# One accumulator bank instead of two and a ring of four score banks instead of three in a two-stage causal attention

## The chip, the cores and the metric

The kernel runs on one core of a Trainium2 chip. The metric is the device time of one execution in microseconds (us). The time of the kernel before is the median of three runs; one further execution was taken with the hardware profiler.

## The reference, cut to what matters

The program is a two-layer block network on x of shape (2, 1024, 512): in each layer a normalisation, an attention, a second normalisation and a feed-forward part. The change touches the attention of both layers, which has 16 heads of width 32 and 1024 tokens in each of the two batch entries:

```python
scores = einsum('bhsl,bhtl->bhst', q_lat, c) * scale
scores = where(tril, scores, -inf)
w = softmax(scores, axis=-1)
oh = einsum('bhst,bhtd->bhsd', w, v)
```

The second layer writes the same thing with other names. Both layers call the same function attention() once, so the change acts on two stages of the program.

## The kernel before

Names of the engines: PE is TensorE (matrix products), PEld its weight loads, DVE is VectorE, ACT is ScalarE, POOL is GpSimd, SP is SyncE (it issues DMAs here).

**Items.** One attention stage has 16 items, one for each index i from 0 to 7 and p in 0, 1; the program numbers them n = 2i + p. An item is two heads of one batch entry over 1024 queries and 1024 keys. It is walked in 12 steps (STEPS): four key blocks of 128 for the first half of the queries (c = 0, 512 columns), then eight for the second half (c = 1). PE takes the steps in six pairs h = 0 to 5.

**Three kinds of products on PE.** score1 (L929) gives scores with the queries on the partitions; DVE takes the row maxima of them (L1073 where the diagonal mask is needed, L1077 where not). score2 (L964) gives the scores with the keys on the partitions, and ACT takes the exponential of them (L1037) into the tiles pt. pv (L954) multiplies pt by the values and adds into an accumulator bank; behind the last pv of a half, ACT copies the bank into the tile res (store, L1023), and two DMAs per head take it on from there. Besides these, turn (L937) transposes the negated maxima, and ACT copies the result into the fourth row group of qs (rows, L1015), so that score2 subtracts the maxima inside the product.

**Run ahead.** The row maxima of an item are made while the item before is worked on. Of its 24 score1 units, 21 are issued in the item before: 5, 5, 5 and 6 of them in the pairs h = 2, 3, 4 and 5 (AHEAD). The other three come first in the item itself. Where the pair before had units as well, they are interleaved with the four score2 of the pair; where more units are left than score2, or in h = 2, they are issued one behind the other. Behind them come turn (in h = 1 and 4) and the four pv matmul pairs of the pair before. In this text the 21 units are called u0 to u20.

**Banks.** The eight PSUM banks are shared out by L789: three for score1 and turn (PS1: 0, 1, 7), three for score2 (PS2: 2, 3, 4), two for pv (POD: 5 for the first half of the queries, 6 for the second). PS1 is a ring: ring_order() writes out the order of all units and turns, each takes the next bank, and bank_free() makes PE wait until the one RING places earlier has been read, by DVE for a unit (s_max) and by ACT for a turn (s_row). RING is 3.

**Accumulators.** The first pv of a half (tb == 0) waits for s_od, the count of ACT's copies. In item n it waits for 2n + c - 1 copies, which means that the copy of the same half of the item before is over. ACT's order of work is written out in item() (L1025): the copy of the second half of the item before stands behind the exponentials of step 1, the copy of the first half behind those of step 5.

**Other work of the stage.** DVE also divides a finished half by its sums (share, L1161 and L1165) once per item from the third item on, between its own three units and u0. POOL splits the operands of the next i into high and low parts (L847, L853), masks the diagonal tiles (L863) and copies values. SP copies the split operands into qs and ks by 12 DMAs per item (stack, L813), behind the last score2 of the item that used these tiles before; PE waits for them ahead of u0 (L980).

Of the kernel before, what the change touches and what calls it, by code (L numbers as in the profile page):

```python
# [746 lines left out]
TURN_OWN, TURN_NEXT = 1, 4  # L747
PTS = 4
LAG = 2
RING = 3  # L750


def pair_units(n, h, last):
# [16 lines left out]
def attention(nc, ctx, t, sem, psum, q_all, k_all, v_all, stack_at, name, o_lo, o_hi, ld):  # L770
# [15 lines left out]
    raw = t.at(f"{name}_raw", [P, 2, N_S1], F32, TAIL + 44)  # L786
    neg = t.at(f"{name}_negmax", [P, 2, 4, HP], F32, TAIL + 44.25)
    res = [t.at(f"{name}_res{p}", [P, S], F32, TAIL + 44.5 + 4 * p) for p in range(2)]
    PS1, PS2, POD = (psum[0], psum[1], psum[7]), psum[2:5], psum[5:7]  # L789
    s_st = [sem(f"{name}_stack{p}") for p in range(2)]  # L790
    s_res, s_inv, s_div, s_ohi, s_olo = ld.s_res, ld.s_inv, ld.s_div, ld.s_ohi, ld.s_olo
    (s_seen, s_split, s_ve, s_init, s_s1, s_max, s_nm, s_mt, s_row, s_s2, s_exp, s_sel, s_pv, s_od, s_nch) = (sem(f"{name}_{n}") for n in (
# [11 lines left out]
    with nc.Block() as block:  # L804
# [106 lines left out]
        @block.tensor  # L911
        def _(pe):
            def bank_free(n, what):

                j = PLACE[n, what] - RING
                if j >= 0:
                    m, before = ORDER[j]
                    if before in ("turn0", "turn1"):
                        pe.wait_ge(s_row, 2 * m + int(before == "turn1") + 1)
                    else:  # L920
                        pe.wait_ge(s_max, N_S1 * m + before + 1)

            def score1(n, u):

                units = S1_UNITS[0] + S1_UNITS[1]
                q, c, a = units[u]
                cols = min(QC, (q + 1) * P - c * QC)
                bank_free(n, u)
                nc.tensor.matmul(bank(n, u)[:, 0:cols], qs[n % 2][0:3 * HD, a, q * P:(q + 1) * P],  # L929
                                 ks[n % 2][0:3 * HD, a, c * QC:c * QC + cols], start=True, stop=True).then_inc(s_s1, 1)  # L930

            def turn(n, hf):

                pe.wait_ge(s_nm, 2 * n + hf + 1)
                bank_free(n, f"turn{hf}")
                for q in range(4):
                    mm = nc.tensor.transpose(bank(n, f"turn{hf}")[:, q * P:(q + 1) * P],  # L937
                                             nm[hf][:, q, :, :].rearrange("p a c -> p (a c)"), t.ident)
                mm.then_inc(s_mt, 1)

            def pv(i, p, s):
                c, tb = STEPS[s]
                at = max(0, tb * P - c * QC)
                if tb == 0:
                    if c == 0:
                        pe.wait_ge(s_ve, item_base(i, p, 1) + 1)
                    if not (isinstance(i, int) and i == 0 and p == 0):
                        pe.wait_ge(s_od, item_base(i, p, 2) + c - 1)
                if DIAG[s]:
                    pe.wait_ge(s_sel, item_base(i, p, NDIAG) + sum(DIAG[:s]) + 1)  # L950
                else:
                    pe.wait_ge(s_exp, item_base(i, p, N_S2) + HP * s + HP)
                for a in range(HP):
                    mm = nc.tensor.matmul(POD[c][64 * a:64 * a + 64, at:QC], ve[p][:, tb, a, :],  # L954
                                          pt[s % PTS][:, a, at:QC], start=(tb == 0), stop=(tb == 4 * c + 3))
                mm.then_inc(s_pv, 1)

            def score2(i, p, s, a):
                c, tb = STEPS[s]
                at = max(0, tb * P - c * QC)  # L960
                u = HP * s + a
                if u >= 3 or not (isinstance(i, int) and i == 0 and p == 0):
                    pe.wait_ge(s_exp, item_base(i, p, N_S2) + u - 2)
                nc.tensor.matmul(PS2[u % 3][:, at:QC], ks[p][:, a, tb * P:(tb + 1) * P],  # L964
                                 qs[p][:, a, c * QC + at:(c + 1) * QC], start=True, stop=True).then_inc(s_s2, 1)

            def item(i, p, prev, nxt):
                n = 2 * i + p
                for h in range(PAIRS):
                    c, tb = STEPS[2 * h]  # L970
                    if tb == 0:
                        pe.wait_ge(s_row, 2 * n + c + 1)
                    ahead = pair_units(n, h, 2 * NI - 1)
                    for s in (2 * h, 2 * h + 1):
                        for a in range(HP):
                            score2(i, p, s, a)
                            if ahead and AHEAD[h - 1]:
                                score1(*ahead.pop(0))
                    if nxt is not None and AHEAD[h] and not AHEAD[h - 1]:
                        pe.wait_ge(s_st[nxt[1]], nxt[0] * (16 * DMAS) + 16 * DMAS)  # L980
                    for m, u in ahead:
                        score1(m, u)
                    if h == TURN_OWN:
                        turn(n, 1)
                    if nxt is not None and h == TURN_NEXT:
                        turn(n + 1, 0)
                    for s in (2 * h - LAG, 2 * h + 1 - LAG):
                        if s >= 0:
                            pv(i, p, s)
                        elif prev is not None:  # L990
                            pv(*prev, NSTEP + s)

            pe.wait_ge(s_init, 6)
            pe.wait_ge(s_st[0], 16 * DMAS)
            for u in range(N_AHEAD):
                score1(0, u)
            turn(0, 0)

            def body(i, first, last):
                item(i, 0, None if first else (i - 1, 1), (i, 1))  # L1000
                item(i, 1, (i, 0), None if last else (i + 1, 0))

            body(0, True, False)
            for i in range(1, NI - 1):
                body(i, False, False)
            body(NI - 1, False, True)
            for s in range(NSTEP - LAG, NSTEP):
                pv(NI - 1, 1, s)

        @block.scalar  # L1010
        def _(act):
            def rows(i, p, hf):
                act.wait_ge(s_mt, item_base(i, p, 2) + hf + 1)
                for a in range(HP):
                    ins = nc.scalar.activation(qs[p][3 * HD:P, a, hf * QC:(hf + 1) * QC],  # L1015
                                               bank(2 * i + p, f"turn{hf}")[64 + HD * a:64 + HD * a + HD, :], ACT.Copy)
                ins.then_inc(s_row, 1)

            def store(i, p, c):
                act.wait_ge(s_pv, item_base(i, p, NSTEP) + (4, 12)[c])  # L1020
                if c == 0 and not (isinstance(i, int) and i == 0):
                    act.wait_ge(s_res[p], i * 64)
                nc.scalar.activation(res[p][:, c * QC:(c + 1) * QC], POD[c][:, :], ACT.Copy).then_inc(s_od, 1)  # L1023

            def item(i, p, prev, nxt):  # L1025
                for s, (c, tb) in enumerate(STEPS):
                    at = max(0, tb * P - c * QC)
                    if s == 9 and p == 0 and i >= 2:
                        ld.high_part(nc.scalar, i - 2, 1)
                    if s == 9 and p == 1 and i >= 1:  # L1030
                        ld.high_part(nc.scalar, i - 1, 0)
                    if s >= PTS or prev is not None:
                        act.wait_ge(s_pv, item_base(i, p, NSTEP) + s - PTS + 1)
                    for a in range(HP):
                        u = HP * s + a
                        act.wait_ge(s_s2, item_base(i, p, N_S2) + u + 1)
                        nc.scalar.activation(pt[s % PTS][:, a, at:QC], PS2[u % 3][:, at:QC],  # L1037
                                             ACT.Exp).then_inc(s_exp, 1)
                    if s == 1 and prev is not None:
                        store(*prev, 1)  # L1040
                    if s == 2 * TURN_OWN + 1:
                        rows(i, p, 1)
                    if s == 3 + LAG:
                        store(i, p, 0)
                    if nxt is not None and s == 2 * TURN_NEXT + 1:
                        rows(*nxt, 0)

            for x, hi in ((q_all, qh), (k_all, kh)):
                nc.scalar.activation(hi[:, :], x[:, 0, :], ACT.Copy).then_inc(s_split, 1)
            rows(0, 0, 0)  # L1050

            def body(i, first, last):
                item(i, 0, None if first else (i - 1, 1), (i, 1))
                item(i, 1, (i, 0), None if last else (i + 1, 0))

            body(0, True, False)
            for i in range(1, NI - 1):
                body(i, False, False)
            body(NI - 1, False, True)
            store(NI - 1, 1, 1)  # L1060
# [1212 lines left out]
```

## Time and profile before

| | us |
|---|---|
| median of 3 runs | 2170.91 |
| lowest, highest | 2170.59, 2171.13 |
| the profiled execution | 2168.07 |
| its span, first to last instruction | 2166.3 |
| first score2 of the first attention stage | 181.38 |
| first score2 of its last item | 534.99 |
| first score2 of the second attention stage | 1146.10 |
| first score2 of its last item | 1500.66 |

The profiled execution ran 2.84 us less than the median. The two stages of attention, 16 items each, take about a third of the span. Within them an item usually takes 22.9 to 23.2 us, and a few take up to 26.1 us.

### The profile page before, as it was taken

The page shows a single profiled execution, that of the slowest core. Times are in us where ns is not written, and L with a number is a line of the kernel's source. Part 1 is how long each engine was busy: PE and PEld are TensorE (multiplying, and loading weights), DVE is VectorE, ACT ScalarE, POOL GpSimd, SP SyncE. Part 2 cuts the span into 40 slices and gives each one's busy share as a digit, 9 for nine tenths or more (in the row PEclk, how much of TensorE's full clock was granted, in tenths as well). Part 3 has the DMA queues.
Part 4 walks back from the last instruction along what each step waited for, and adds up shares of the span by engine and source line. Part 5 has one row for each costly group of instructions (what it writes and reads, how often), then busy time and mean ns, then how long its engine had stood idle before and what let it go on. Part 6 is the DMA issues. An engine that isn't in the chain of part 4 may idle for free. (4 is left out here: it accounts for less than half of the span.)

```text
span 2166.3 us, 26155 instructions
## 1 busy us (share of the span) xinstructions
PE 1919.6 (89%) x8776; PEld 1332.7 (62%) x8776; DVE 1250.5 (58%) x2679; ACT 799.1 (37%) x1524; POOL 475.8 (22%) x624
## 2 busy tenths in 40 slices
PE   6978999999865999669979999999859999999996
PEld 4564544545655777437855554544738888888885
DVE  5565677777685444365335677777654444544443
ACT  2144556555152555232005556566042121221110
POOL 0002233442322333100002334331401111111111
PEclk9987999999986999889988999999989999999998
DMA  7103334334452566771022443342430000000002
GB/s 290 44 12 87 79 88 102 84 80 105 167 204 102 189 213 205 284 293 36 1 50 48 103 93 78 88 105 71 170 136 1 30 30 30 15 15 29 30 1 78
DMA packets 67244, 209.21 MB, mean 97 GB/s; under 512 B 13744, under 2 KB 14384, under 8 KB 62256
## 3 DMA queue, kind: packets, MB, share of 16 engines
q1 hardware_dynamic: 60880, 187.18, 28.5%
q0 software_dynamic: 6240, 20.45, 2.9%
q8 instruction: 68, 1.11, 0.2%
q14 instruction: 56, 0.46, 0.1%
HBM read 105.09 MB, written 35.39 MB: 65 GB/s over the span
## 5 line engine op out<-in xcount | busy, mean ns | idle before, releaser
L1037 ACT ACTIVATE at_pt<-bank 128x512 f32<-128x512 f32 (+3 forms) x768 | 324.6, 496 | 240.2 <-PE bank L964 239.4
L1073 DVE CUSTOM_DVE_ANT_0 bank<-bank,neg_row 128x128 f32<-128x128 f32 (+3 forms) x512 | 242.1, 513 | 160.9 <-PE bank L929 160.6
L929 PE MATMUL bank<-at_ks,at_qs 96*128 96x512 f32 (+3 forms) x768 | 266.0, 389 | 52.9 <-DMA at_ks<-at_kh 32.4
L954 PE MATMUL bank<-at_pt,at_ve 128*64 128x512 f32 (+3 forms) x1536 | 295.0, 506 | 0.0
L964 PE MATMUL bank<-at_qs,at_ks 128*128 128x512 f32 (+3 forms) x768 | 269.9, 391 | 28.2 <-ACT at_pt L1037 25.6
L964 PEld LDWEIGHTS bank<-at_qs,at_ks 128*128 128x128 f32 x768 | 141.2, 194 | 173.6 <-issue 75.3
L863 POOL TENSOR_SCALAR_AFFINE_SELECT at_pt<-at_pt 128x256 f32<-128x256 f32 x256 | 104.1, 406 | 521.4 <-ACT at_pt L1037 519.3
L929 PEld LDWEIGHTS bank<-at_ks,at_qs 96*128 96x128 f32 x768 | 149.3, 199 | 104.1 <-issue 32.7
L1882 PE MATMUL bank<-h_l1b_hi,ffn_whi 128*128 128x512 f32 x512 | 200.0, 391 | 9.8 <-DVE h_l1b_lo L2010 9.8
L1882 PE MATMUL bank<-h_l1b_lo,ffn_whi 128*128 128x512 f32 x512 | 199.9, 390 | 0.0
L1882 PE MATMUL bank<-h_l1b_hi,ffn_wlo 128*128 128x512 f32 x512 | 199.7, 390 | 0.0
L1077 DVE TENSOR_REDUCE at_raw<-bank 128x1 f32<-128x512 f32 x256 | 167.6, 686 | 49.0 <-PE bank L929 45.7
L2022 POOL TENSOR_TENSOR ffn_hidlo<-ffn_hid,ffn_hidhi 128x512 fp32r<-128x512 f32 x64 | 82.6, 1290 | 485.5 <-ACT ffn_hidhi L1931 485.5
L1927 ACT ACTIVATE ffn_act<-bank 128x512 f32<-128x512 f32 x64 | 38.3, 599 | 368.4 <-PE bank L1882 368.4
L954 PEld LDWEIGHTS bank<-at_pt,at_ve 128*64 128x64 f32 x1536 | 94.8, 138 | 126.7 <-issue 96.6
L1964 DVE TENSOR_TENSOR ffn_hid<-ffn_act,bank 128x512 f32<-128x512 f32 x64 | 44.0, 688 | 205.9 <-ACT ffn_act L1927 205.9
L1882 PEld LDWEIGHTS bank<-h_l1b_hi,ffn_whi 128*128 128x128 f32 x512 | 96.5, 188 | 30.2 <-issue 10.0
L1882 PEld LDWEIGHTS bank<-h_l1b_hi,ffn_wlo 128*128 128x128 f32 x512 | 96.5, 189 | 20.1
L1882 PEld LDWEIGHTS bank<-h_l1b_lo,ffn_whi 128*128 128x128 f32 x512 | 96.5, 189 | 20.0
L1980 DVE TENSOR_TENSOR ffn_tmp<-bank,gate 128x512 f32<-128x512 f32 x128 | 79.5, 684 | 48.7 <-PE bank L1897 48.7
L1161 DVE RECIPROCAL k_l<-k_l 128x256 f32<-128x256 f32 x64 | 107.4, 1719 | 0.0
L1712 DVE TENSOR_TENSOR moe_wolo<-moe_wo,moe_wohi 128x1024 fp32r<-128x1024 f32 x39 | 47.8, 1226 | 94.2 <-ACT moe_wohi L1591 94.2
(315 smaller groups left out, 3452.8 us busy)
## 6 DMA issues: line engine op xcount, KB each, us to landing
moe_wo<-in_L_ffn_wo SPq DMA_DIRECT2D x39, 512.0 KB, 4.1
at_qs<-at_qh SPq DMA_DIRECT2D x128, 128.0 KB, 2.3
at_ks<-at_kh SPq DMA_DIRECT2D x128, 128.0 KB, 2.3
wmod<-in_L_wmod SPq DMA_DIRECT2D x12, 1024.0 KB, 11.6
at_ks<-at_kl SPq DMA_DIRECT2D x64, 128.0 KB, 2.3
at_qs<-at_ql SPq DMA_DIRECT2D x64, 128.0 KB, 2.3
k_l<-at_res SPq DMA_DIRECT2D x64, 128.0 KB, 2.4
moe_wi<-in_L_ffn_wi SPq DMA_DIRECT2D x8, 1024.0 KB, 7.9
```

The lines of the kernel that those rows point to most:

```text
L863: nc.gpsimd.affine_select(here, here, pattern=[[0, HP], [1, P]], compare_op=ALU.is_ge, fill=0.0, base=0, channel_multiplier=-1).then_inc(s ...
L929: nc.tensor.matmul(bank(n, u)[:, 0:cols], qs[n % 2][0:3 * HD, a, q * P:(q + 1) * P], ks[n % 2][0:3 * HD, a, c * QC:c * QC + cols], start=T ...
L954: mm = nc.tensor.matmul(POD[c][64 * a:64 * a + 64, at:QC], ve[p][:, tb, a, :], pt[s % PTS][:, a, at:QC], start=(tb == 0), stop=(tb == 4 * ...
L964: nc.tensor.matmul(PS2[u % 3][:, at:QC], ks[p][:, a, tb * P:(tb + 1) * P], qs[p][:, a, c * QC + at:(c + 1) * QC], start=True, stop=True).t ...
L1037: nc.scalar.activation(pt[s % PTS][:, a, at:QC], PS2[u % 3][:, at:QC], ACT.Exp).then_inc(s_exp, 1)
L1073: nc.vector.tensor_tensor_reduce(out=here, in0=here, in1=t.neg_row[:, QC - n:QC], scale=-1.0, scalar=3e38, op0=ALU.add, op1=ALU.min, accum ...
L1077: nc.vector.tensor_reduce(raw[:, p, u:u + 1], here, AX.X, ALU.max, negate=True).then_inc(s_max, 1)
L1161: dve.reciprocal(self.den[:, i, part], self.den[:, i, part]).then_inc(self.s_inv, 1)
L1712: tt(wo_lo[j % 3][:, :, :].rearrange("p c d -> p (c d)"), wo_raw[j % 3][:, :], wo_hi[j % 3][:, :, :].rearrange("p c d -> p (c d)").bitcast ...
L1882: mm = nc.tensor.matmul(bank[c][:, :], w[:, k, col], z[:, T, k, :], start=(k == 0 and r == 0), stop=(k == KC - 1 and r == 2))
L1980: nc.vector.tensor_tensor(tmp[:, sub, :], ACC[sub][:, :], t.gate[:, layer, 1, T // NH, :], ALU.mult).then_inc(s_tmp, 1)
L2022: nc.gpsimd.tensor_tensor(hid_lo[c][:, :], hid[c][:, :], hid_hi[c][:, :].bitcast(F32), ALU.subtract).then_inc(s_lo, 1)
```

## The change

Both halves of an item now use bank 5 as accumulator. The first pv of a half waits for one copy more than before: in item n for 2n + c copies, so that the copy of the half just before is over, whichever half that was. Bank 6 becomes the fourth bank of the score1 ring, and RING is 4, so that a unit or a turn waits for the one four places earlier. Nothing is computed otherwise, and no instruction is added on the engines.

```diff
-RING = 3
+RING = 4
...
-    PS1, PS2, POD = (psum[0], psum[1], psum[7]), psum[2:5], psum[5:7]
+    PS1, PS2, POD = (psum[0], psum[1], psum[7], psum[6]), psum[2:5], psum[5]
...
                 if tb == 0:
                     if c == 0:
                         pe.wait_ge(s_ve, item_base(i, p, 1) + 1)
-                    if not (isinstance(i, int) and i == 0 and p == 0):
-                        pe.wait_ge(s_od, item_base(i, p, 2) + c - 1)
+                    if i or p or c:
+                        pe.wait_ge(s_od, item_base(i, p, 2) + c)
...
-                    mm = nc.tensor.matmul(POD[c][64 * a:64 * a + 64, at:QC], ve[p][:, tb, a, :],
+                    mm = nc.tensor.matmul(POD[64 * a:64 * a + 64, at:QC], ve[p][:, tb, a, :],
                                           pt[s % PTS][:, a, at:QC], start=(tb == 0), stop=(tb == 4 * c + 3))
...
-                nc.scalar.activation(res[p][:, c * QC:(c + 1) * QC], POD[c][:, :], ACT.Copy).then_inc(s_od, 1)
+                nc.scalar.activation(res[p][:, c * QC:(c + 1) * QC], POD[:, :], ACT.Copy).then_inc(s_od, 1)
```

## Rows read from the trace of the kernel before

**Rows 1.** The page: busy time of each engine, share of the span, instructions.

```profile
PE 1919.6 (89%) x8776; PEld 1332.7 (62%) x8776; DVE 1250.5 (58%) x2679; ACT 799.1 (37%) x1524; POOL 475.8 (22%) x624
```

**Rows 2.** Busy time in one item: stretch, length, engines, clock, DMA share, GB/s.

```profile
348.42:371.36 22.94, 21.55 (x107) 11.57 (x105) 17.44 (x49) 13.87 (x31) 5.18 (x11) 1.00 0.40 92
```

**Rows 3.** PE's waits over both attention stages: us in total, times, longest.

```profile
PE bank L929 <- DVE at_raw L1073: 10.7, 30, 1.2
...
PE bank L937 <- DVE at_raw L1077: 5.9, 30, 0.2
PE bank L929 <- DVE at_raw L1077: 5.2, 31, 0.5
```

**Rows 4.** Timeline of PE in that item: start, us, instruction, idle and releaser.

```profile
356.62 0.38 PE L929 MATMUL bank<-at_ks,at_qs 96*128 96x256 f32 x1 [0.17 <-DVE at_raw L1073]
356.87 0.44 PE L929 MATMUL bank<-at_ks,at_qs 96*128 96x384 f32 x1
...
359.49 0.40 PE L964 MATMUL bank<-at_qs,at_ks 128*128 128x512 f32 x1
359.73 0.40 PE L929 MATMUL bank<-at_ks,at_qs 96*128 96x512 f32 x1
360.08 0.49 PE L929 MATMUL bank<-at_ks,at_qs 96*128 96x512 f32 x1
...
364.13 0.28 PE L929 MATMUL bank<-at_ks,at_qs 96*128 96x256 f32 x1
364.60 0.30 PE L937 MATMUL bank<-const,at_nm 128*128 128x128 f32 x1 [0.20 <-DVE at_raw L1077]
...
367.25 0.28 PE L929 MATMUL bank<-at_ks,at_qs 96*128 96x256 f32 x1
367.37 0.29 PE L964 MATMUL bank<-at_qs,at_ks 128*128 128x256 f32 x1
...
368.68 0.45 PE L929 MATMUL bank<-at_ks,at_qs 96*128 96x384 f32 x1
369.27 0.50 PE L929 MATMUL bank<-at_ks,at_qs 96*128 96x512 f32 x1 [0.15 <-DVE at_raw L1077]
```

**Rows 5.** Timeline of DVE in the same item: the maxima of u16 and u17.

```profile
367.93 1.29 DVE L1077 TENSOR_REDUCE at_raw<-bank 128x1 f32<-128x512 f32 x2
```

**Rows 6.** Timelines of ACT and PE: a copy, and the next half's first pv.

```profile
351.06 0.60 ACT L1023 ACTIVATE at_res<-bank 128x512 f32<-128x512 f32 x1 [0.19 <-PE bank L954]
...
352.70 0.65 PE L954 MATMUL bank<-at_pt,at_ve 128*64 128x512 f32 x2
```

**Rows 7.** A stack's last two DMA issues, u0 behind them, and times to landing.

```profile
397.84 1.22 SPq L813 DMA_DIRECT2D at_ks<-at_kh  x2
...
402.11 0.51 PE L929 MATMUL bank<-at_ks,at_qs 96*128 96x128 f32 x3
...
DMA to landing us min/median/max: 2.3/2.4/3.8
```

**Rows 8.** Timelines of DVE, POOL and PE where the division runs late, and undisturbed.

```profile
282.78 2.21 DVE L1165 TENSOR_TENSOR h_l0a<-h_l0a,k_l 128x256 f32<-128x256 f32 x2
...
355.06 0.69 DVE L1165 TENSOR_TENSOR h_l0a<-h_l0a,k_l 128x256 f32<-128x256 f32 x2
...
282.50 1.04 POOL L847 CAST at_qh<-h_l0a 128x1024 fp32r<-128x1024 f32 x1 [0.90 <-issue]
...
285.31 0.39 PE L929 MATMUL bank<-at_ks,at_qs 96*128 96x256 f32 x1 [1.15 <-DVE at_raw L1073]
```

**Rows 9.** The clock behind that stall, and the first score2 of three items.

```profile
285.00:289.00 4.00, 3.69 (x14) 2.40 (x15) 2.10 (x11) 1.09 (x2) 2.38 (x2) 0.58 0.00 0
...
276.14 0.50 PE L964 MATMUL bank<-at_qs,at_ks 128*128 128x512 f32 x1
...
301.53 0.50 PE L964 MATMUL bank<-at_qs,at_ks 128*128 128x512 f32 x1
...
324.50 0.50 PE L964 MATMUL bank<-at_qs,at_ks 128*128 128x512 f32 x1
```

## The prediction, made before the kernel was run

> **What bounds the kernel now.** I read the page first. PE is busy for 89% of the span and no other engine is near it [rows 1], so time is lost or won where PE stands still. The second view is the busy time in one ordinary item, from one first score2 to the next: 22.94 us, of which PE is busy 21.55, DVE 17.44 and ACT 13.87, at full clock [rows 2]. PE is the bound of the item, but it stands still for 1.4 us in it, and DVE has 5.5 us to spare. The third view says whom PE waits for in the two attention stages: for DVE, as the reader of the score banks, 30 + 30 + 31 times, 10.7 + 5.9 + 5.2 = 21.8 us [rows 3]. Thirty is the number of stretches in which an item runs ahead for the next one (15 in each stage): each run-ahead stretch stops at the same three places. That is what a fourth bank acts on.
>
> The waits table counts an idle time only from the modelled end of the matmul before. PE is pipelined, so I compare starts with starts in the timeline [rows 4], and this makes the loss larger than the table's.
>
> **The change part by part.** I follow one run-ahead stretch, item 348.42 to 371.36, with units u0 to u20.
>
> *h = 2, u0 to u4 without score2 between them.* u3 must now wait for the maximum of u0 and starts at 356.62; u4 starts 0.25 later [rows 4]. With four banks u3 is free at once, and u4 is the one that waits for u0. u4 takes the place of u3, so the pv behind it come 0.25 us earlier.
>
> *h = 3, u9.* The last unit has no score2 ahead of it: 0.35 us behind u8, where a 512-column matmul takes its successor in 0.24 [rows 4]. With four banks u9 waits for u5, long read. Gain 0.11.
>
> *h = 4, the turn.* It follows u14, a 256-column unit, after 0.47 us; another 256-column unit is followed after 0.12 [rows 4]. It waits for u12, with four banks for u11, which DVE has read one 512-column unit earlier. Gain 0.35 at most; the profile's own idle time, 0.20, is the least. I take 0.32, near the upper end, because such a unit takes DVE about 0.6 us (half of the 1.29 for two) [rows 5], more than the whole delay.
>
> *h = 5, u18, u19, u20 in a row.* u19 starts at 368.68, when DVE is through with u16, and u20 at 369.27, when it is through with u17; DVE has these two in one run of 1.29 us from 367.93 [rows 4, 5]. With four banks u19 needs u15 and u20 needs u16. So u20 starts where u19 starts now: gain 0.59.
>
> Sum of a stretch: 0.25 + 0.11 + 0.32 + 0.59 = 1.27 us; 30 stretches give 38.1 us. Bounds: nothing but the table's idle time, 21.8 us [rows 3]; or every wait gone, which adds the idle times 0.17 and 0.15 that in my reading stay with u4 and u20 [rows 4], and 0.03 at the turn: 1.62 us, 49 us in all. I stay with 1.27, because the rows say unit by unit what DVE has still to read.
>
> Where does the time go next? To nothing that I find in the item: DVE's 17.44 us of work still fit into 21.7, and ACT's 13.87 too [rows 2].
>
> *The single accumulator* costs nothing in my sum. The first pv of a half now also waits for the copy of the half before. That copy takes 0.60 us and starts at 351.06, so it is over at 351.66; the pv starts at 352.70, 1.04 later [rows 6]. The order of work keeps it so: the last score2 ahead of these pv waits for a PS2 bank, which is freed by an exponential that stands behind the copy on ACT. PE can't come to the pv before the copy is over, however early it is. If that cover were gone, this is what would stand behind the wait: every pv, score1 and score2 that follows on PE, and behind score2 ACT's exponentials, and DVE behind score1.
>
> A rule of the Trainium skill speaks against this part: PSUM — Partial Sum Buffer, section "PSUM bank collisions raise a hardware error", has TensorE and a reader kept apart by bank or quadrant, so a copy and the next half's products that used to overlap in two banks would now follow one another. By that rule a copy is added to the chain in each half (the third rival gives the time); in the trace they do not overlap now either.
>
> *The late division.* In 30 stretches u3 waits 10.7 us [rows 3]; at the ordinary 0.17 [rows 4] it would be 5.1. The other 5.6 are five stretches with about 1.0 more, and a little in two others. There DVE's multiplications of share take 2.21 us and not 0.69, while POOL runs a cast that began 0.28 us before them, and u3 waits 1.15 [rows 8]. POOL starts when the stack of DMAs has landed, and that is fixed by the last score2 of the item before; DVE's division starts from the item's own units. Between these two points lies the gain of h = 5. So the division moves 0.59 us ahead of the cast: the first multiplication escapes, and the second about does. Between 0 and 5.6 us; I take 4.5.
>
> *The clock.* Behind that stall the granted clock is 0.58 over 4 us, so the lower of its two levels, 1.2 GHz, for most of them; ahead of it PE stood still for 1.15 us [rows 8, 9]. The item 276.14 to 301.53 has the stall and the low clock and takes 25.39; the item from 324.50 to 348.42 has the stall alone and takes 23.92 [rows 2, 9]. The low clock costs 1.47. Four of the five stalls have it, 5.9 us. If the stall goes, what PE did before the clock fell goes too; I take 4, between 0 and 5.9.
>
> *The stack of DMAs.* SP issues 12 DMAs at some 0.6 us each behind the last score2. The last is issued at about 398.5 and lands 2.4 later, at 400.9; PE needs it at 402.11 [rows 7]. Of the lead of 1.2 us the gain of h = 5 takes 0.59, so 0.6 is left. But some DMA lands 3.8 after its issue [rows 7], 1.4 over the usual; such a stack is late, and its stretch loses up to 0.59 of its gain. Between 0 and 30 x 0.59 = 17.7 us; the median lies 0.1 above the minimum, so late ones are few, and I take 3, five stretches.
>
> No DMA, no copy and no matmul is added. The semaphore waits are as many as before, but for one at the start of each stage.
>
> Sum: 38.1 + 4.5 + 4 - 3 = 43.6 us less. The profiled execution took 2168.07 us, which gives 2124.5; the median of the runs is 2.84 higher, 2170.91, so a median of about **2127** is forecast.
>
> **The rivals.**
>
> *First, the gain is only what the waits table holds.* Then the starts that I compare were delayed by something else, such as the weight load of the next matmul, and a deeper ring takes out the 21.8 us of idle time alone: 2149. For it speaks that 0.35 for a 512-column matmul at u9 shows no idle time in the table. Against it, DVE's run ends where u20 starts, to within 0.05 us.
>
> *Second, the stack becomes the bound.* If the DMAs were late in every stretch, 0.59 x 30 is lost, and the division is not moved against the cast either, nor the clock: 38.1 - 17.7 = 20.4, 2151. It decides from the point at which a landing is more than 0.6 later than usual. With half of the stretches late it is some 2137.
>
> *Third, slower: the accumulator becomes a serial step.* The place is the first pv of a half. It decides when the lead of 1.04 us falls below zero, which needs a pv that does not stand behind score2 on PE. Each half then waits for the copy, 0.60, and for the hand-over to it, 0.19 [rows 6]: 0.79 us in 2 x 31 places, 49 us, against a gain of 43.6: 2176.
>
> *Fourth, no change.* DVE would be the true bound of the run-ahead, so that the fourth bank only fills once and the same waits come one unit later. Against it: DVE is idle for 5.5 us of an item [rows 2], and it catches up between the bursts. Time 2171.
>
> **How the numbers follow.** My forecast 0.68, its own range 2117 to 2140: up to 5.6 + 5.9 for the division and the clock and no late DMA takes it to 2121, and a little more of the remaining waits to 2117; neither of the two and a third of the stacks late gives 2171 - 38 + 6 = 2139. First rival 0.13, second 0.09, third 0.05, fourth 0.05. The range 2117 to 2151 takes in the first and second and leaves out the other two. A measurement of this kernel tells about 0.2%, 4.3 us, from no change. Faster by more: 0.90; within it: 0.05; slower by more: 0.05.
>
> **What would show it.** In the timeline of PE: u3 follows u2 after 0.12 us and u4 waits; u19 follows u18 after 0.18, and u20 starts 0.59 earlier; the turn follows u14 at once. In the waits table PE's 21.8 us for DVE fall to about a third. An ordinary item takes 21.7 us and not 22.94. PE has no wait for L1023. The five long stalls and the low clock behind them become fewer. The prediction is wrong if the item stays near 22.9, which would be DVE; if PE waits for at_ks in many items, which would be the stack; or if pv waits for at_res.

## The result and the profile after

The changed kernel takes 2112.92 us (median of 4 runs, 2108.46 to 2119.06) against 2171.02 for the kernel before (4 runs, 2170.59 to 2171.56). The ratio is 0.9739, with a 95% interval of 0.9715 to 0.9763: 58 us, 2.6% faster. That is the predicted sign, with a gain 14 us larger than forecast, and it lies below the range.

The page of the changed kernel comes first. PE's share is the same 89% as in [rows 1]; it has lost 28.6 us of busy time, and the span is 49.0 us shorter (2117.3 against 2166.3 us).

```profile
PE 1891.0 (89%) x8776; PEld 1328.4 (63%) x8776; DVE 1241.0 (59%) x2679; ACT 798.6 (38%) x1524; POOL 475.1 (22%) x624
```

Next the windows of the changed kernel: one ordinary item of the first stage, which answers to [rows 2], and two stretches at a low clock (columns as there).

```profile
293.16:314.70 21.54, 20.73 (x106) 11.44 (x104) 17.43 (x50) 13.86 (x31) 5.17 (x11) 1.00 0.43 99
...
496.00:504.00 8.00, 7.85 (x26) 4.83 (x28) 5.37 (x20) 3.23 (x6) 0.00 (x0) 0.57 0.57 164
1372.00:1380.00 8.00, 7.83 (x31) 4.78 (x32) 5.58 (x20) 3.47 (x6) 0.00 (x0) 0.79 0.22 52
```

The item takes 21.54 us and not 22.94. DVE and ACT have the same work in it as before. The idle time of PE is 0.8 us and not 1.4; the rest of the difference is PE's modelled busy time, 20.73 and not 21.55.

The waits of PE in the changed kernel, from 187 to 1480 us, answer to [rows 3]:

```profile
PE bank L964 <- ACT at_pt L1037: 25.6, 69, 0.6
PE bank L929 <- DMA at_ks<-at_kh: 18.5, 6, 15.3
...
PE bank L929 <- DVE at_raw L1077: 0.5, 1, 0.5
...
PE bank L929 <- DVE at_raw L1073: 0.2, 1, 0.2
```

Of 21.8 us for DVE, 0.7 is left, in two places. The waits for ACT, which are score2's for a PS2 bank, have not changed (25.4 before) and are now the largest group in the attention stages. Of the 18.5 us for the stack's DMAs, 15.3 are the opening of the second stage, where nothing is there to cover it; the other five, 3.2 us, were one of 0.4 in the kernel before. There is no wait for the copy at L1023 in the table.

The timeline of PE in that item answers to [rows 4] (a row with x2 or more holds several matmuls one behind the other):

```profile
300.73 1.12 PE L929 MATMUL bank<-at_ks,at_qs 96*128 96x128 f32 x5
301.77 0.44 PE L954 MATMUL bank<-at_pt,at_ve 128*64 128x256 f32 x2
...
304.26 0.64 PE L929 MATMUL bank<-at_ks,at_qs 96*128 96x512 f32 x2
...
304.83 0.65 PE L954 MATMUL bank<-at_pt,at_ve 128*64 128x512 f32 x2
...
308.22 0.51 PE L929 MATMUL bank<-at_ks,at_qs 96*128 96x512 f32 x2
308.57 0.38 PE L937 MATMUL bank<-const,at_nm 128*128 128x128 f32 x2
...
312.08 1.04 PE L929 MATMUL bank<-at_ks,at_qs 96*128 96x384 f32 x3
...
313.05 0.65 PE L954 MATMUL bank<-at_pt,at_ve 128*64 128x512 f32 x2
```

The five units of h = 2 are one row without an idle time, as are the three of h = 5; the turn follows u14 (308.455) after 0.12 us. None of these instructions names DVE as a releaser. The timelines of ACT and PE at the accumulator, answering to [rows 6]:

```profile
295.84 0.60 ACT L1023 ACTIVATE at_res<-bank 128x512 f32<-128x512 f32 x1 [0.23 <-PE bank L954]
...
297.48 0.65 PE L954 MATMUL bank<-at_pt,at_ve 128*64 128x512 f32 x2
```

The copy is over at 296.44 and the first pv of the next half starts at 297.48, 1.04 us later: the same lead as before, though the bank is now the same one. Over both stages the shortest such lead is 0.97 us, before and after.

### The profile page after: what moved, and what is told of

Same layout as the page of the kernel before. It is cut to its first block and busy times, and to the rows that moved or that the text cites. A ratio compares the mean times of both kernels' runs of the same rounds, so it can differ in the third digit from the quotient of the medians.

```text
span 2117.3 us, 26157 instructions
## 1 busy us (share of the span) xinstructions
PE 1891.0 (89%) x8776; PEld 1328.4 (63%) x8776; DVE 1241.0 (59%) x2679; ACT 798.6 (38%) x1524; POOL 475.1 (22%) x624
## 5 line engine op out<-in xcount | busy, mean ns | idle before, releaser
L1073 DVE CUSTOM_DVE_ANT_0 bank<-bank,neg_row 128x128 f32<-128x128 f32 (+3 forms) x512 | 241.9, 514 | 140.3 <-PE bank L929 140.1
L929 PE MATMUL bank<-at_ks,at_qs 96*128 96x512 f32 (+3 forms) x768 | 244.1, 375 | 38.3 <-DMA at_ks<-at_kh 35.2
L929 PEld LDWEIGHTS bank<-at_ks,at_qs 96*128 96x128 f32 x768 | 143.8, 199 | 70.5 <-issue 32.7
```

What stands on the lines that cost most here:

```text
L1073: nc.vector.tensor_tensor_reduce(out=here, in0=here, in1=t.neg_row[:, QC - n:QC], scale=-1.0, scalar=3e38, op0=ALU.add, op1=ALU.min, accum ...
```

## The experiments

Line numbers in a run's rows are those of its own kernel: where an edit adds lines, those behind it move (L1165 is L1167 in the third run).

**1. The changed kernel again.** No edit.

> The changed kernel once more, to see which part of its time is steady. Theory: the run-ahead stretch is 1.4 us shorter in each of the 30 items, and what differs from run to run is how often the DMA stack is late, because its lead over u0 is now some 0.65 us and not 1.3. Then an item without a late stack takes 21.5 us again, the median is 2113 +- 4 us, the runs spread over 5 to 10 us, and within the attention stages the sum of PE's waits for at_ks tells slow executions from quick ones. Rival: the spread comes from the clock in stages outside attention; then the time between the first and last item of each stage repeats to 1 us and the rest of the program varies.

Measured: 2115.43 us (5 runs, 2112.05 to 2119.26) against 2170.83 for the kernel before, whose runs here spread from 2164.45 to 2174.14. Ratio 0.9747, interval 0.9733 to 0.9761. The profiled execution took 2113.88 us, which is 54.2 less than the profiled one of before; its two stages take 326.57 and 326.95 us from first to last first score2, where before they took 353.61 and 354.55. That is 54.6, the whole of the gain: the rest of the program is unchanged. These runs spread more than the four of before in the first comparison.

**2. One accumulator bank, the ring left at three.** This is the half of the change that could only cost; the sixth bank lies idle.

```diff
-RING = 4
+RING = 3
```

> The accumulator part alone: both halves in bank 5, but RING stays 3, so bank 6 is not used. Theory: the copy is always over before PE comes to the first pv of the next half, so nothing changes: 2171 +- 2 us, an ordinary item 22.94 us. Rival: the copy becomes a step of the chain, 0.79 us in 62 places, 2220 us.

Measured: 2168.78 us (12 runs, 2165.89 to 2172.92), ratio 0.9996, interval 0.9985 to 1.0007. PE's waits in this kernel, over both stages:

```profile
PE bank L929 <- DVE at_raw L1073: 10.9, 30, 1.2
...
PE bank L937 <- DVE at_raw L1077: 5.9, 30, 0.2
PE bank L929 <- DVE at_raw L1077: 5.1, 30, 0.5
```

They are those of [rows 3] to 0.2 us, and no wait for L1023 has come in. The single accumulator costs nothing that can be measured, so the whole gain is the ring's. The third rival falls.

**3. The kernel before, with the late division taken out alone.** POOL's splitting of the operands of the next i waits until DVE has finished the division whose result it would otherwise run beside.

```diff
+                    if i >= 2:
+                        pool.wait_ge(s_div, (i - 1) * NH * CUT)
                     high(i + 1)
```

> The kernel before with one wait added: POOL's cast for the next i waits until the division of that item is over. Nothing else of the change is in it. Theory: the late divisions vanish, and with them the low clock behind them: 5.6 + 5.9 us less, 2160 us, PE's wait for L1073 falls from 10.7 to 5.1 us in the two stages. Rival: the low clock comes anyhow; then 5.6 us less, 2165. Second rival: the cast, some 0.5 us later, makes the stack late: 2171 or more.

Measured: 2155.35 us (6 runs, 2148.94 to 2157.97), ratio 0.9925, interval 0.991 to 0.9939: 15.5 us, more than was expected. The timelines of DVE and POOL at the place of [rows 8], and the windows of the two stages:

```profile
284.16 0.69 DVE L1167 TENSOR_TENSOR h_l0a<-h_l0a,k_l 128x256 f32<-128x256 f32 x2
...
285.11 1.04 POOL L847 CAST at_qh<-h_l0a 128x1024 fp32r<-128x1024 f32 x1 [2.13 <-DVE h_l0a L1167]
...
190.00:530.00 340.00, 319.31 (x1533) 170.48 (x1531) 247.30 (x715) 201.94 (x451) 119.47 (x197) 1.00 0.39 90
1152.00:1490.00 338.00, 317.97 (x1530) 170.24 (x1530) 247.31 (x716) 201.21 (x451) 116.48 (x195) 1.00 0.39 91
```

The multiplications take 0.69 us and the cast starts behind them. The clock is full in both windows, which leave out the start of the stages, and from first to last first score2 the stages take 347.73 and 347.53 us, 12.9 less than before. With three score banks still in place, PE's wait for L1073 falls from 10.7 us [rows 3] to 5.1. So the late divisions with the low clock behind them cost some 11 us of the profiled execution, apart from the ring. The other 1.9 of the 12.9 us are one item that had a late stack and a low clock in the kernel before and not here (24.97 and 23.05 us; the rows stand in the part on the prediction).

**4. The changed kernel, with the result's DMAs ahead of the stack's.** It was meant to make the stack late by a known time.

```diff
+                    result(i - 1, p)
                     stack(i, p)
-                    result(i - 1, p)
```

> The changed kernel with SP's order turned round: the four result DMAs go out ahead of the twelve of the stack, so that the stack lands 4 x 0.63 = 2.5 us later. Theory: the lead is 0.65 us in the changed kernel, so u0 waits 1.9 us in some 28 stretches, 53 us: 2166 us. Rival: the stack has more room than that (some other wait stands in front of u0); then the time stays at 2113.

Measured: 2391.16 us (4 runs), ratio 1.1017, interval 1.0998 to 1.1037. The expectation of 2166 is missed by far. The waits and one window of this kernel, and SP's timeline:

```profile
PE bank L929 <- DMA at_ks<-at_kh: 93.4, 12, 8.7
...
200.00:640.00 440.00, 319.90 (x1433) 180.67 (x1429) 235.02 (x666) 194.75 (x426) 111.95 (x188) 0.82 0.30 70
...
303.58 1.14 SPq L820 DMA_DIRECT2D h_l0a<-at_res  x2
...
306.04 1.22 SPq L813 DMA_DIRECT2D at_qs<-at_qh  x2
```

I had counted the result's four DMA issues as the delay. But the result waits for the copy of the second half, which ACT makes only in the next item, and the stack was queued behind that wait. In the item of these rows, which starts at 300.23, the stack's first issue comes 5.8 us behind the first score2; in the changed kernel it comes 2.4 us ahead of it. That is some 8 us of delay and not 2.5, and a mean clock of 0.82. What follows is only that u0 has to wait when its stack is late; as a price of a small lateness the run is worth nothing.

**5 and 6. A stack that is longer by two issues, in the kernel before and in the changed one.** Two of the twelve copies are cut in two halves, so SP issues 14.

```diff
-    DMAS = 12
+    DMAS = 14
...
-                            sp.dma_start(to[HD * r:HD * r + HD, a, :].bitcast(F32), src).then_inc(s_st[p], 16)
+                            halves = (0, QC, S) if r == 0 and to is qs[p] else (0, S)
+                            for lo, hi in zip(halves, halves[1:]):
+                                sp.dma_start(to[HD * r:HD * r + HD, a, lo:hi].bitcast(F32),
+                                             src[:, lo:hi]).then_inc(s_st[p], 16)
```

> The kernel before, with two of the twelve copies of a stack cut into halves, so that SP issues 14 and the stack lands some 1.27 us later. Theory: the lead of 1.3 us just covers it, so that only the some eight stacks that were late already cost more, about 5 us; and the cast, which waits for the stack, moves behind the division, so that the late divisions and the low clock go, 12.9 us as in the run with the waiting cast: some 2163 us. Rival: a lead of zero makes u0 wait in every item: 2171 or more.

> The changed kernel with the same cut. Theory: the lead is 0.65 us here, so u0 waits 0.62 us in each of 28 stretches and up to 1.27 in those that were late already: 18 to 22 us more than the changed kernel, 2133 to 2137, an ordinary item 22.1 us. Rival: the stack has room and u0 stands behind something else: 2115.

Measured: before with 14 issues, 2176.94 us (6 runs, 2169.36 to 2180.74), ratio 1.004, interval 1.0027 to 1.0053. Changed with 14 issues, 2162.22 (10 runs, 2152.66 to 2172.23), ratio 0.997, interval 0.9953 to 0.9987. The same two issues cost the kernel before 6 us by the medians, 9 by the ratio, and the changed one 47 to 49. PE's waits for the stack and for L1073's maxima (here L1076), first in the kernel before with 14 issues:

```profile
PE bank L932 <- DMA at_ks<-at_kh: 20.7, 10, 16.5
...
PE bank L932 <- DVE at_raw L1076: 5.1, 30, 0.2
```

and then the stack alone in the changed one with 14, with the window of its second stage:

```profile
PE bank L932 <- DMA at_ks<-at_kh: 37.1, 29, 16.5
...
1137.00:1487.00 350.00, 327.73 (x1555) 180.72 (x1556) 251.55 (x723) 209.57 (x463) 122.71 (x204) 0.96 0.38 88
```

Without the opening (16.5) PE waits 4.2 us in 9 places in the one and 20.6 in 28 in the other. In the kernel before the two issues just used up the lead of the stack [rows 7]: u0 starts 0.04 to 0.1 us behind the landing, and 0.04 is what it takes where PE waits for it; an item usually took 23.05 us. The 6 to 9 us are a net price. The later landing also made the cast later and took the late divisions away, as expected: PE waits 5.1 us for L1073's maxima and not 10.7 [rows 3], worth some 11 us by the third experiment. The expected 2163 is missed all the same, because thirteen stacks were late where the expectation counted some eight, two of them with a low clock behind them (items of 26.55 and 25.45 us). In the changed kernel every stack is late. An item takes 22.2 us, 0.7 more than with 12 issues, as expected; but in nine places the clock falls to 1.2 GHz for 3.4 to 6.8 us behind a late stack, which I had not expected, and 2133 to 2137 is missed by 25 us. So a stack that has lost its lead costs more than its lateness. The second rival names a real danger: in the changed kernel it stands one issue away.

**7. The changed kernel, with four of the twelve copies issued from ACT's queue.** They are those of the third row group, and stand behind the item's last exponential.

```diff
+                    if r == 2 and i:
+                        continue
...
+            def stack_last(i, p):
+                act.wait_ge(s_split, i * 6 + 6)
+                act.wait_ge(s_s2, item_base(i, p, N_S2) - N_S2)
+                for part, to in ((ql, qs[p]), (kh, ks[p])):
+                    for a in range(HP):
+                        src = part[64 * p + HD * a:64 * p + HD * a + HD, :].bitcast(F32)
+                        nc.scalar.dma_start(to[HD * 2:HD * 2 + HD, a, :].bitcast(F32), src).then_inc(s_st[p], 16)
...
+                if i + 1 < NI:
+                    stack_last(i + 1, p)
```

> The changed kernel with four of the twelve copies of a stack issued from ACT's queue, behind the item's last exponential, where ACT has nothing to do. The stack lands some 2.5 us earlier. Theory: no late stack any more, 5 us less than the changed kernel, 2110, and runs that lie closer together. Rival: the earlier cast meets the division again and u3 or u4 waits for a late division as before: 2115 or more. Second rival: ACT issues at 0.6 us each on its way to the next item's exponentials: 2.4 us an item, up to 2180.

Measured: 2131.35 us (5 runs, 2128.55 to 2132.48), ratio 0.9821, interval 0.9807 to 0.9835: 16 us slower than the changed kernel, where 2110 was expected. No stack is late and all but a few items take 22.14 us, but that is 0.64 more than 21.5. The timeline of ACT at the end of an item, and PE behind it:

```profile
313.18 1.11 ACT L1047 ACTIVATE at_pt<-bank 128x256 f32<-128x256 f32 x4 [0.59 <-PE bank L966]
314.07 1.36 ACTq L1033 DMA_DIRECT2D at_qs<-at_ql  x2
315.46 2.22 ACTq L1033 DMA_DIRECT2D at_ks<-at_kh  x2
317.78 1.85 ACT L1047 ACTIVATE at_pt<-bank 128x512 f32<-128x512 f32 x4 [3.50 <-PE bank L966]
...
318.43 0.44 PE L966 MATMUL bank<-at_qs,at_ks 128*128 128x384 f32 x1 [0.38 <-ACT at_pt L1047]
```

The four issues hold ACT for 3.6 us, until 317.68. The next item's exponentials start at once behind them, at 317.78, so they were due by then, and PE waits 0.38 us for the bank that they should have freed. An engine with 8 us to spare in an item has no 3.6 us in one piece. In one item of the second stage the issues take longer and PE waits 1.47 us for ACT, at 1375.66; the clock falls behind that too, and the item takes 24.85 us.

**8. The changed kernel with the wait of the third experiment.**

```diff
+                    if i >= 2:
+                        pool.wait_ge(s_div, (i - 1) * NH * CUT)
                     high(i + 1)
```

> The changed kernel with the cast waiting for the division, as in the third run. Theory: the change has already moved the division ahead of the cast, so nothing is left to gain: 2115 +- 3 us. Rival: a part of the late division is left in the changed kernel: up to 6 us less.

Measured: 2117.16 us (4 runs, 2113.61 to 2120.66), ratio 0.9762, interval 0.9745 to 0.978, which takes in the changed kernel's ratio in the first experiment (0.9747) and overlaps with the interval of the first comparison. The wait that gave 15.5 us in the kernel before gives nothing here. The ring has taken all late divisions away by itself.

**9. The changed kernel, with only two of the twelve copies on ACT's queue,** those of kh into ks. The edit is that of the seventh run, for one operand.

```diff
                     for part, to in ((x, qs[p]), (y, ks[p])):
+                        if r == 2 and i and to is ks[p]:
+                            continue
                         for a in range(HP):
```

> The changed kernel with two, not four, of the twelve copies of a stack issued from ACT's queue: 1.4 us of issuing, which ends before the next item's first exponential is due, and the stack lands some 1.27 us earlier. Theory: an ordinary item stays at 21.5 us and no stack is late any more (-5 us), but in the even items the cast starts 1.27 us earlier too and meets the division again: five or so late divisions with the low clock behind some of them (+5 to +13): 2115 to 2123. Rival: the division stays ahead of the cast; then 2110.

Measured: 2108.97 us (5 runs, 2104.26 to 2109.76) against 2168.6 (9 runs), ratio 0.9716, interval 0.9693 to 0.974. The interval overlaps with both of the changed kernel's, so no gain is shown; no division came late, against the expectation. The timelines of SP and ACT in this kernel, and the window of the stack:

```profile
371.15 1.14 SPq L815 DMA_DIRECT2D at_qs<-at_qh  x2
371.21 1.36 ACTq L1032 DMA_DIRECT2D at_ks<-at_kh  x2
372.33 1.64 SPq L815 DMA_DIRECT2D at_ks<-at_kh  x2
...
376.74 1.27 SPq L815 DMA_DIRECT2D at_qs<-at_ql  x2
...
371.00:379.00 8.00, 7.52 (x42) 4.05 (x42) 7.17 (x17) 4.88 (x13) 4.34 (x9) 1.00 0.83 173
```

The last issue starts at 377.39, lands at 380.44, and u0 starts at 381.09: a lead of 0.65, no longer than with all twelve on SP (0.4 to 0.7 in most items of the first experiment). Two issues fewer on SP do not shorten the stack, because SP's other issues become slower (1.64 us for a pair, where [rows 7] has 1.22), and the core moves the same 173 GB/s as in the stretch of a stack in the first experiment. Items still take 21.5 us, and six stacks are late. The idea that SP's issue rate sets the landing falls.

**10, 11 and 12. The ninth kernel with the cast wait, and two other shares of the run-ahead.** The tenth adds the wait of the third experiment. The other two change one line more: the first of the two added lines is that of the eleventh, the second that of the twelfth.

```diff
-AHEAD = [0, 0, 5, 5, 5, 6]
+AHEAD = [0, 0, 4, 5, 6, 6]
+AHEAD = [0, 0, 4, 6, 6, 5]
```

> As the run before, and the cast waits for the division. Theory: neither late stacks nor late divisions, 30 items of 21.5 us: 2108 to 2111 us, runs within 5 us of each other. Rival: the waiting cast delays the split of the operands and so the next stack: 2115.

> As the run before, with the 21 units of the run-ahead shared out 4, 5, 6, 6 and not 5, 5, 5, 6, so that the burst without score2 between its units is as long as the ring. Theory: nothing waits for u0 in the pair h = 2, 0.2 to 0.3 us in each of 30 stretches: 2101 to 2105. Rival: the sixth unit of h = 4 brings a wait of the same size there: 2109.

> The same with 4, 6, 6, 5 units. Theory: the burst at the end of h = 5 is one unit shorter as well, so that the rest of its wait goes, 0.15 us a stretch: 2097 to 2102. Rival: a burst of two bare units in h = 3, where DVE has the long maxima and the casts of the negated maxima to do, waits instead: 2105 or more.

Measured: the tenth 2111.06 us (2109.38 to 2115.26), 0.9742 with 0.9719 to 0.9765, the same as the ninth. The eleventh 2102.22 (2098.89 to 2106.08), 0.9695 with 0.967 to 0.972. The twelfth 2102.64 (2099.64 to 2107.26), 0.9698 with 0.9674 to 0.9722. In the changed kernel u4 still waited for u0. With four units in h = 2, the ring of four takes the burst without that wait. PE in the ninth kernel and then in the eleventh:

```profile
381.09 1.11 PE L931 MATMUL bank<-at_ks,at_qs 96*128 96x128 f32 x5
382.13 0.87 PE L956 MATMUL bank<-at_pt,at_ve 128*64 128x256 f32 x8
```

```profile
380.13 0.62 PE L933 MATMUL bank<-at_ks,at_qs 96*128 96x128 f32 x4
380.68 0.87 PE L958 MATMUL bank<-at_pt,at_ve 128*64 128x256 f32 x8
```

Five units hold the pv back for 1.04 us, four for 0.55; the fifth costs less among the score2 of h = 4. An ordinary item of the eleventh kernel takes 21.22 us, 0.28 less. The tenth kernel differs from the eleventh in that one line alone: the medians lie 8.8 us apart, and the slowest run of the eleventh is below the fastest of the tenth. Against the changed kernel in the first experiment (0.9733 to 0.9761) it is 13 us in the medians, and the intervals are apart. The eleventh and the twelfth are the best versions of this study and not told apart; the further 0.15 us a stretch expected of the twelfth did not come. In the twelfth the stack's lead is down to 0.1 to 0.35 us, so the next bound is in sight.

## Why the prediction was wrong in size

The mechanism held: the ring's stops went, the late divisions went with them, and the single accumulator cost nothing. What failed is the size of the terms of the sum, all in one direction. The run-ahead was put at 38.1 us and gave 43.2; the late division and its clock were put at 4.5 + 4 and gave 11.1; the first items of the stages were put at nothing and gave some 2.5. The measured 2112.92 lies 4 us below a range whose low end stopped short of the text's own bounds. The gain is 54.2 us in profiled executions (2168.07 to 2113.88, first experiment), where the sum said 43.6:

| term | predicted | measured | from |
|---|---|---|---|
| 30 run-ahead stretches | 38.1 | 43.2 | ordinary item 22.94 to 21.50 |
| late division and its low clock | 4.5 + 4 | 11.1 | the seven items of the kernel before with one |
| late stacks | -3 | -2.6 | 5.2 in nine stretches of the first experiment, 2.6 in three of the kernel before |
| what is left | 0 | 2.5 | the first items, see below |
| sum | 43.6 | 54.2 | |

*Run-ahead.* "I stay with 1.27" was too little. Measured from start to start, in an ordinary item of each kernel: h = 2 gave 0.25 and h = 5 gave 0.59, both as predicted. At h = 3 it was 0.20 and not 0.11: with u9 at once behind u8, the pv behind u9 starts 0.09 sooner as well. At h = 4 it was 0.38 and not 0.32: the turn follows u14 after 0.12 us where it took 0.47 [rows 4], and the transpose behind it gains a little too. The text read only the stalled instruction's own delay; the one behind it was delayed as well. The four make 1.42, and the item is shorter by 1.44. The bound given as 1.62 held it, and at h = 2 u4 kept its wait as said (u3 to u4 0.33 us, u2 to u3 0.17).

*Late division and clock.* "I take 4.5" and "I take 4" each cut down a term that went nearly whole. Nothing is left of it in the changed kernel: PE waits 0.2 us for L1073, and the wait of the eighth experiment finds nothing to remove. The bounds in the text were 5.6 and 5.9, 11.5 together. The five items of the kernel before with a long stall and the two with a short one are 11.1 us longer than seven ordinary ones. The text counted four low clocks behind five stalls, which is right. A fifth low clock of that kernel stands behind a late stack and not behind a division:

```profile
1437.84 0.60 PE L929 MATMUL bank<-at_ks,at_qs 96*128 96x128 f32 x3 [0.37 <-DMA at_ks<-at_kh]
...
1439.00:1443.00 4.00, 4.00 (x16) 2.76 (x16) 2.05 (x9) 1.79 (x3) 3.47 (x3) 0.57 0.13 30
```

Its item took 24.97 us. It belongs to the late stacks, and it is in the main why the third experiment's 12.9 us are more than 11.1. The cause of the late division is shown by that experiment: with the cast behind the multiplications, these take 0.69 us and not 2.21. The Trainium skill (SBUF — State Buffer, section "Who interferes with whom") says that GpSimd's ports are VectorE's second pair, held exclusively. The trace agrees, with 2.21 against 0.69 us; what such a hold costs through PE and its clock, some 11 us here, stands only in the runs.

*Late stacks.* "I take 3, five stretches" was near: nine stretches of the first experiment's trace have no lead, and cost about 5.2 us. Three stretches of the kernel before had none either and cost 2.6, 2.0 of it in the item above, so the change adds 2.6. In most others of the changed kernel the lead is 0.4 to 0.7 us, 0.6 was predicted. SP in the profile of the changed kernel, and PE at a late stack:

```profile
231.91 1.22 SPq L813 DMA_DIRECT2D at_ks<-at_kh  x2
...
236.04 1.22 PE L929 MATMUL bank<-at_ks,at_qs 96*128 96x128 f32 x5 [0.47 <-DMA at_ks<-at_kh]
```

Here PE stands still for 0.47 us. In this profile two late stacks are followed by the low clock shown above, 0.57 at 496 and 0.79 at 1372; their items take 25.53 and 23.80 us. That is a likely part of why the changed kernel's runs spread over 10 us: between its two profiled executions the two stages differ by 7.3 us (660.8 and 653.5) and the whole times by 5.2. The text let a late stack cost up to 0.59 us, the gain of h = 5, and did not give it a low clock of its own, though the kernel before shows one.

*What is left.* The first items of the two stages took 25.74 and 26.09 us before, and 22.32 and 24.09 in the first experiment: 5.4 us less, of which the run-ahead explains 2.9. They ran partly at 1.2 GHz in both kernels, for longer in the kernel before. What shortened that was not tried; in the first profile of the changed kernel these items took 24.26 and 24.07, so a part of the 2.5 us changes from execution to execution.

*The scale.* Adding 2.84 us to come from the profiled execution to the median was adding scatter: in the later groups the kernel before ran between 2160 and 2175 us, with medians from 2168.6 to 2170.83.

*The range.* The text's bounds, 1.62 us for 30 stretches and 11.5 for division and clock, add up to some 60 us, a median near 2111. The range stopped at 2117, because the low end counted "a little more of the remaining waits" and not the bound that had been given for them.

*The rivals.* The first (only the table's 21.8 us) is refuted: the ring gave twice that. The second holds for some stretches, about 5 us in place of 17.7, and became the bound in every stretch when two issues were added (sixth experiment). The third is refuted by the second experiment. The fourth is refuted: DVE keeps up with 17.43 us of work in 21.54.

## What to carry to other kernels

Measure what a wait costs from start to start, and over the instruction behind it too: the waits table showed 21.8 us where 43 were to be had. A second accumulator bank is not needed where the order of the queues already puts its reader ahead of the next writer; a bank is worth more in a ring that bursts run through, and here a burst as long as the ring was better than one unit more. Before an item is shortened, look at the lead of what is timed by its length: here the stack of DMAs had some 0.65 us left, the time of one issue, and two more issues undid 47 of 55 us.

## What the runs showed of the hardware

The twelve copies of a stack land 0.64 us apart in the median, 128 KB each, whether one queue issues them (first experiment) or two (ninth): with two, SP's issues get slower (most 0.59 us, some 1.0) and the last landing stays where it was. Issuing from ACT's queue mostly takes 0.5 to 1.3 us of ACT per DMA (seventh experiment).

A short stop of PE costs more than itself if the clock falls behind it. Stops of 0.45 to 1.8 us for a late stack were followed in nine places of the sixth experiment by 3.4 to 6.8 us at 1.2 GHz, and stops of similar size in other places of it (0.42 to 1.64 us) were not; what tells them apart was not found.
